# Composed weight blocks moved from a scan to behind it, and another reading order for one down product

## The chip, the cores and the metric

The kernel runs on all 8 cores of one Trainium2 chip. Each core does the same program on its own 4096 x 1024 slice of the input (one of 8 batch entries); there is no traffic between cores. The metric is the device time in microseconds (us) of the slowest core. PE is the matmul engine (TensorE), DVE the vector engine, ACT the scalar engine, POOL is GpSimd, SP is the engine that only issues transfers.

## The reference

Two layers stand one behind the other, each inside a "sandwich" of layernorms. What matters here:

```
x = x + LN(attn(LN(x)));  x = x + LN(ffn(LN(x)))
attn: h = LN(x);  v = h Wv;  o = sigmoid(h Wo);  gates from h Wf, h Wi
      scores = exp(log_i + cumsum(log_f) - ..), causal, rows normalised
      x = x + o * (scores v)
      m = LN(x) W1;  m = square(max(m, 0.01 m));  x = x + m W2        (1024 -> 3072 -> 1024)
ffn:  W1 = sum over the 32 best of 256 experts: w_k A_k B_k           (1024 x 4096)
      W2 = the same for the second matrix                             (4096 x 1024)
      out = gelu(x W1) W2
```

The ffn's W1 doesn't depend on x, so the kernel can compose it whenever PE has time.

## The kernel before

The 4096 rows are 32 tiles of 128 rows. The attention is linear in the state, so it runs as a **scan** over the tiles: step k of 32 (PE's loop, lines 843 to 865) does the numerator `num(k)` into psC, the state update `state(k)` into psC, the v projection of the next tile `proj_v(k + 1)` into psA and the o projection `proj_o(k + 1)` into psB (16 matmuls of 128x512 each). DVE adds biases (`evac_o`, `evac_v`), builds the numerator and the state, and takes the moments of tile k + 6; ACT does the tanh of the gate, normalises tile k + 6, and copies composed blocks out. Every fourth step (k % 4 == 3) also makes the gates of the next four tiles: `gates1` to `gates4` on DVE and ACT, with an exp and a log whose table ACT has to load, between two tanh.

**Composed blocks.** The ffn's W1 comes as 64 blocks. `compose(j)` is 16 matmuls of 128x512 (line 749): `resw` (the scaled A, bf16, made by ACT's `scale_a` at line 1714 from gathered `sga`) times `blk` (the gathered B). ACT's `evac(j)` (line 1744) copies the bank into `wst`, and after each even block `store_pair` stores the last pair to memory; there are two `wst` buffers, so `evac(2p)` waits until the store of pair p - 2 has landed. `blk` has two buffers of 8 blocks each; POOL gathers the next 8 blocks in four pieces behind the first four blocks of the current 8 (`gather_after`, line 546).

`COMPS` (line 26) says how many blocks each step of the scan takes: none in steps 0 and 1, one in steps with k % 4 == 3, two in the others. A first block stands behind `num(k)`, a second one behind `proj_v(k + 1)`. That is 52 blocks (`NLOOP`). In the scan they all use the bank psD, so each waits for the copy of the one before it; the other 12 are done behind the scan (line 866) in three banks in turn (psD and the two halves of psA).

**Behind the scan** the attention's MLP gets its weights. SP loads `w1a` in 8 chunks of 1.5 MB into two buffers `w1st` (lines 399 to 405); the first is issued when the last `proj_o` is done. ACT scales each chunk into `w1a_b` (line 1822) and DVE sums it into `accw` (line 1382). On ACT the order is written out by hand: after each chunk come two `evac`s as long as there are blocks left, and behind chunks 2 to 5 one tile of `rows_of_h2` (line 1800), which waits for POOL's `rstd1` of that tile; blocks that are still left after chunk 7 come last. SP transposes that tile by DMA (line 349) between its loads of chunks. POOL's list here is: the gathers that belong to blocks 48 to 51 (those that weren't done in the scan, lines 597 to 600), four `rstd1`, then the loads of `w2a_b`: pieces 4 and 5 (line 606, after chunk 6 and block 55) and pieces 0 to 3 (line 610, after block 63). They overwrite `blk` and `resw`.

**The MLP** goes in 8 groups of 4 tiles. `up(g)` (line 885) makes 24 products psC/psD/psE, 8 matmuls each; before the first one PE waits for the copies of all 64 blocks and for all 8 chunks. ACT adds the bias (`prel`, line 1849), DVE does the leaky part (line 1455), and the square goes into `mT`: the even ones by ACT (line 1854), the odd ones by DVE (line 1460). `down(u)` for the 4 tiles of the group reads all 24 squares with two matmuls each (line 902). The first of all, `down(0)`, reads squares 16 to 23 first and then 0 to 15, and waits for piece fb // 4 of `w2a_b` at every fourth. During `up(g)` ACT also does `rows_of_h2` of the next group's tiles, which waits until the transpose of the tile two before has landed. POOL adds a bias row to `xr` (`add_b2`, line 566) before `down(0)` ends.

After the MLP come the composition of the ffn's W2 and its two large products (lines 922 and 1051), which the change doesn't touch.

Of the kernel before, what the change touches and what calls it, by code (L numbers as in the profile page):

```python
# [14 lines left out]
S, D, NT = 4096, 1024, 32  # L15
# [7 lines left out]


FIRST = 2
COMPS = [0 if k < FIRST else (1 if k % 4 == 3 else 2) for k in range(NT)]
COMP0 = [sum(COMPS[:k]) for k in range(NT + 1)]
NLOOP = COMP0[NT]

# [33 lines left out]
def build_program():  # L63
# [258 lines left out]
    with nc.Block() as block:  # L322
# [347 lines left out]
        def _(e):  # L670
# [220 lines left out]
            def down(u):  # L891
                g, i = u // 4, u % 4
                if u >= 2:
                    e.wait_ge(s_yb, u - 1)
                order = list(range(24)) if u else list(range(16, 24)) + list(range(16))
                for a, fb in enumerate(order):
                    if i == 0:
                        e.wait_ge(s_sqd if fb % 2 else s_sqa, 12 * g + fb // 2 + 1)
                    if u == 0 and fb % 4 == 0:
                        e.wait_ge(s_w2a[fb // 4], 16)  # L900
                    for n in range(2):
                        mm = e.matmul(psAB[u % 2][:, n * 512:(n + 1) * 512],  # L902
                                      mT[:, fb * 512 + i * 128:fb * 512 + (i + 1) * 128],
                                      w2a_b[:, fb * 1024 + n * 512:fb * 1024 + (n + 1) * 512],
                                      start=(a == 0), stop=(a == 23))
                mm.then_inc(s_f2, 1)
# [3 lines left out]
            for g in range(NG):  # L910
                up(g)
                if g == 0:
                    e.wait_ge(s_b1p, 1)
                for i in range(4):
                    down(4 * g + i)
# [1096 lines left out]
```

## Time and profile before

| | before |
|---|---|
| time, median of 3 runs | 2260.0 us (2256.21 to 2551.43) |
| the profiled execution's own time | 2265.89 us |
| its span on the slowest core | 2264.3 us |
| spans of the 8 cores | 2246.4 to 2264.3 us |
| PE busy | 2176.4 us, 96% |
| DVE / ACT / POOL busy | 1394.7 / 808.6 / 356.9 us |
| PE's share of the chain that ended last | 87% |

PE is busy nearly all the time, so the table alone says only that PE does nothing in 88 us of the span. Where these are has to be read by stage: the scan lies between about 70 and 518 us, the stretch behind it between 518 and 579 us, and the first group of the MLP between 579 and 677 us.

### The profile page before, as it was taken

What the parts mean: (1) busy time and instruction counts of PE and PEld (TensorE: products, weight loads), DVE (VectorE), ACT (ScalarE), POOL (GpSimd) and SP (SyncE); (2) the same over time, 40 slices, a digit from 0 to 9 for tenths busy, and PEclk for the clock granted to TensorE, in tenths of its full rate; (3) what the DMA queues carried; (4) which work ended last, traced back from release to release, by engine and by line L of the source; (5) the groups of instructions that cost most, each with busy time, mean ns of one, the idle gap of its engine ahead of it and who ended that gap; (6) DMA issues with size and microseconds to landing.
All of it is one profiled execution on the core that took longest, in us unless ns stands there. A gap on an engine that the chain in (4) does not pass through costs nothing.

```text
span 2264.3 us, 32349 instructions; the slowest of 8 cores (2246.4 to 2264.3 us)
## 1 busy us (share of the span) xinstructions
PE 2176.4 (96%) x10276; PEld 988.2 (44%) x10276; DVE 1394.7 (62%) x2197; ACT 808.6 (36%) x1091; POOL 356.9 (16%) x443
## 2 busy tenths in 40 slices
PE   6899999998789999999999999999999989999997
PEld 3344444443334444444444444444444434444443
DVE  4667777665656656656655755666566565555564
ACT  4643333324525435434435210144454431111111
POOL 1221222102132322321322411000000000000000
PEclk9999999999899999999999999999999989999999
DMA  9766555539963543543435898463553555545443
GB/s 239 237 174 143 140 142 128 134 102 282 222 154 103 145 132 96 149 135 95 133 117 188 186 194 184 128 148 99 153 121 93 150 140 186 177 156 189 176 162 118
DMA packets 234360, 348.29 MB, mean 154 GB/s; under 512 B 105297, under 2 KB 170833, under 8 KB 227537
## 3 DMA queue, kind: packets, MB, share of 16 engines
q1 hardware_dynamic: 212594, 272.80, 41.0%
q0 software_dynamic: 14688, 56.63, 13.4%
q10 hardware_dynamic: 6912, 16.78, 1.9%
q8 instruction: 87, 1.43, 0.3%
q14 instruction: 79, 0.65, 0.1%
HBM read 252.85 MB, written 109.05 MB: 160 GB/s over the span
## 4 chain that ended last, share of the span: by engine, by line
PE 87%; DMA 7%; DVE 2%; issue 1%; ACT 1%; POOL 1%; SPq 0%; DVEq 0%; ACTq 0%; POOLq 0%
PE psC L922 9%; PE psA L922 9%; PE psD L749 7%; PE psC L885 7%; PE psA L902 7%; PE psB L902 6%; PE psA L1051 6%; PE psC L1051 6%; PE psA L674 5%; PE psB L674 4%; PE psD L885 3%; PE psD L922 3%; PE psE L885 3%; PE psE L922 3%; PE psE L1051 2%; PE psD L1051 2%
## 5 line engine op out<-in xcount | busy, mean ns | idle before, releaser
L530 POOL TENSOR_TENSOR mva<-mva,powc 128x1 f32<-128x1 f32 x64 | 52.5, 820 | 1013.1 <-DVE mva L1166 1013.1
L749 PE MATMUL psD<-blk,resw 128*128 128x512 bf16 x896 | 202.5, 379 | 3.7 <-ACT resw L1714 2.3
L885 PE MATMUL psC<-h2T,w1a_b 128*128 128x512 bf16 x768 | 175.2, 381 | 19.0 <-ACT w1a_b L1822 17.3
L902 PE MATMUL psA<-w2a_b,mT 128*128 128x512 bf16 x768 | 171.7, 383 | 7.1 <-ACT mT L1854 5.8
L1455 DVE SCALAR_TENSOR_TENSOR prel<-prel 128x512 f32<-128x512 f32 x192 | 134.0, 718 | 63.0 <-ACT prel L1849 62.7
L902 PE MATMUL psB<-w2a_b,mT 128*128 128x512 bf16 x768 | 168.4, 379 | 0.0
L749 PEld LDWEIGHTS psD<-blk,resw 128*128 128x128 bf16 x896 | 87.4, 98 | 110.1 <-issue 5.1
L1929 ACT ACTIVATE pb<-pb,mva 128x1024 f32<-128x1024 f32 x32 | 39.7, 1242 | 262.7 <-POOL mva L532 262.7
L885 PEld LDWEIGHTS psC<-h2T,w1a_b 128*128 128x128 bf16 x768 | 75.3, 98 | 111.1 <-issue 23.2
L902 PEld LDWEIGHTS psA<-w2a_b,mT 128*128 128x128 bf16 x768 | 75.4, 98 | 100.8 <-issue 12.2
L674 PE MATMUL psA<-wv_b,hT 128*128 128x512 bf16 x512 | 117.4, 383 | 0.0
L674 PE MATMUL psB<-wo_b,hT 128*128 128x512 bf16 x512 | 115.7, 379 | 0.0
L902 PEld LDWEIGHTS psB<-w2a_b,mT 128*128 128x128 bf16 x768 | 75.1, 98 | 90.6
L922 PE MATMUL psA<-xraw,w1p 128*128 128x512 bf16 x384 | 95.5, 384 | 11.1 <-DVE cu L1480 11.1
L1219 DVE TENSOR_TENSOR ob<-psB,bop 128x1024 f32<-128x1024 f32 x32 | 39.1, 1223 | 98.4 <-PE psB L674 98.4
L885 PE MATMUL psD<-h2T,w1a_b 128*128 128x512 bf16 x384 | 90.7, 379 | 5.0 <-ACT prel L1849 5.0
L922 PE MATMUL psC<-xraw,w1p 128*128 128x512 bf16 x384 | 94.9, 384 | 0.0
L1854 ACT ACTIVATE mT<-prel 128x512 bf16<-128x512 f32 x96 | 60.4, 629 | 93.2 <-DVE prel L1455 93.2
L885 PE MATMUL psE<-h2T,w1a_b 128*128 128x512 bf16 x384 | 90.7, 379 | 0.0
L524 POOL TENSOR_TENSOR mv<-mv,powc 128x2 f32<-128x2 f32 x32 | 45.1, 1409 | 281.8 <-DVE mv L1161 281.7
L1805 ACT ACTIVATE yb<-yb,mvb 128x1024 f32<-128x1024 f32 x32 | 39.7, 1241 | 138.9 <-POOL mvb L532 138.9
L1051 PE MATMUL psC<-w2g,gT 128*128 128x512 bf16 x384 | 87.0, 383 | 0.8 <-ACT pb L1879 0.8
(278 smaller groups left out, 3859.4 us busy)
## 6 DMA issues: line engine op xcount, KB each, us to landing
g_scr<-gst SPq DMA_DIRECT2D x64, 512.0 KB, 3.3
gT<-g_scr SPq DMA_DIRECT2D x16, 2048.0 KB, 8.9
xs<-x SPq DMA_DIRECT2D x32, 512.0 KB, 6.3
xb_scr<-xs SPq DMA_DIRECT2D x32, 512.0 KB, 5.9
xa<-xb_scr SPq DMA_DIRECT2D x32, 512.0 KB, 4.4
xr<-xb_scr SPq DMA_DIRECT2D x32, 512.0 KB, 4.1
xo<-x SPq DMA_DIRECT2D x32, 512.0 KB, 4.1
x_scr<-x SPq DMA_DIRECT2D x32, 512.0 KB, 4.9
```

What stands on the lines that cost most here:

```text
L524: e.tensor_tensor(m[:, 4:6], m[:, 2:4], powc, op=ALU.pow).then_inc(*po.up())
L530: e.tensor_tensor(m[:, 3:4], m[:, 2:3], powc[:, 0:1], op=ALU.pow).then_inc(*po.up())
L674: mm = e.matmul(ps[:, n * 512:(n + 1) * 512], hT[t % 6][:, c * 128:(c + 1) * 128], w[:, c * 1024 + n * 512:c * 1024 + (n + 1) * 512], star ...
L749: mm = e.matmul(cbank(j), resw[:, (i // 4) * 8192 + q * 512 + (i % 4) * 128:(i // 4) * 8192 + q * 512 + (i % 4 + 1) * 128], blk[n % 2][:, ...
L885: mm = e.matmul(fcb[j % 4], w1a_b[:, c * HA + fb * 128:c * HA + (fb + 1) * 128], h2T[g % 2][:, c * 512:(c + 1) * 512], start=(c == 0), sto ...
L902: mm = e.matmul(psAB[u % 2][:, n * 512:(n + 1) * 512], mT[:, fb * 512 + i * 128:fb * 512 + (i + 1) * 128], w2a_b[:, fb * 1024 + n * 512:fb ...
L922: mm = e.matmul(bank[:, 0:n], lhs(i), rhs[:, i * n:(i + 1) * n], start=(first and i == 0), stop=(i == k - 1), skip_group_check=not first)
L1051: mm = e.matmul(bank, lhs(i), rhs(i), start=(first and i == 0), stop=(i == 15), skip_group_check=not first)
L1455: v.scalar_tensor_tensor(pr, pr, 0.01, pr, op0=ALU.mult, op1=ALU.max).then_inc(s_lk, 1)
L1805: a.activation(yb[u % 2], yb[u % 2], AF.Identity, bias=m[:, 4:5], scale=m[:, 3:4]).then_inc(s_yn, 1)
L1854: a.activation(mT[:, (fb - 1) * 512:fb * 512], prel[(i - 1) % 4], AF.Square).then_inc(s_sqa, 1)
L1929: a.activation(t, t, AF.Identity, bias=m[:, 4:5], scale=m[:, 3:4]).then_inc(s_yn5, 1)
```

## The change

Two edits. `COMPS` gives one block instead of two to steps 2 to 11 (new name `LIGHT`); steps 3, 7 and 11 had one already, so seven blocks leave these steps. `NLOOP` falls from 52 to 45, and 19 blocks instead of 12 stand behind the scan. All blocks keep their order, so a block is made by a later step than before. `down(0)` now reads squares 16 to 19, then 0 to 15, then 20 to 23.

```diff
 FIRST = 2
-COMPS = [0 if k < FIRST else (1 if k % 4 == 3 else 2) for k in range(NT)]
+LIGHT = 12
+COMPS = [0 if k < FIRST else (1 if k < LIGHT or k % 4 == 3 else 2) for k in range(NT)]
 COMP0 = [sum(COMPS[:k]) for k in range(NT + 1)]
 NLOOP = COMP0[NT]
...
                 if u >= 2:
                     e.wait_ge(s_yb, u - 1)
-                order = list(range(24)) if u else list(range(16, 24)) + list(range(16))
+                order = list(range(24)) if u else list(range(16, 20)) + list(range(16)) + list(range(20, 24))
                 for a, fb in enumerate(order):
```

## Rows read from the trace of the kernel before

**Rows 1.** The page's slices: busy tenths of PE in 40 equal slices

```profile
PE   6899999998789999999999999999999989999997
```

**Rows 2.** Windows: busy us (count) of PE, PEld, DVE, ACT, POOL; clock, DMA share, GB/s

```profile
182.00:240.00 58.00, 57.82 (x304) 27.17 (x305) 40.71 (x74) 22.55 (x31) 10.52 (x11) 1.00 0.57 137
518.50:562.10 43.60, 42.08 (x192) 18.53 (x192) 25.38 (x25) 25.25 (x20) 10.52 (x9) 1.00 0.99 305
562.10:579.40 17.30, 0.00 (x0) 0.00 (x0) 7.75 (x3) 8.44 (x6) 4.58 (x6) 0.59 1.07 290
579.40:625.30 45.90, 44.23 (x240) 20.31 (x241) 31.22 (x50) 23.07 (x35) 5.14 (x9) 0.97 1.06 201
625.30:646.10 20.80, 13.68 (x49) 4.96 (x48) 8.65 (x7) 3.66 (x5) 4.83 (x2) 0.75 0.73 145
```

**Rows 3.** Waits of PE, 491 to 680 us: total, times, longest

```profile
PE psC L885 <- ACT w1a_b L1822: 17.3, 1, 17.3
PE psA L902 <- ACT mT L1854: 5.8, 2, 3.0
PE psC L885 <- ACT prel L1849: 1.6, 1, 1.6
```

**Rows 4.** Timeline of PE in scan step 5: second block, then o projection

```profile
146.75 3.62 PE L749 MATMUL psD<-blk,resw 128*128 128x512 bf16 x16
150.20 3.62 PE L674 MATMUL psB<-wo_b,hT 128*128 128x512 bf16 x16
```

**Rows 5.** Timeline of DVE in the scan: step 3, then steps 7, 8 and 9

```profile
112.58 0.16 DVE L1190 TENSOR_TENSOR lg<-mn,ln 128x8 f32<-128x8 f32 x1
...
169.45 1.23 DVE L1219 TENSOR_TENSOR ob<-psB,bop 128x1024 f32<-128x1024 f32 x1 [2.95 <-PE psB L674]
...
181.61 1.21 DVE L1219 TENSOR_TENSOR ob<-psB,bop 128x1024 f32<-128x1024 f32 x1
...
197.09 1.22 DVE L1219 TENSOR_TENSOR ob<-psB,bop 128x1024 f32<-128x1024 f32 x1 [4.87 <-PE psB L674]
```

**Rows 6.** Timeline of ACT in scan step 2

```profile
106.52 2.00 ACT L1714 ACTIVATE resw<-sga,sw 128x2048 bf16<-128x2048 f32 x1 [2.62 <-DMA sga<-a1t,idxu]
...
110.48 0.21 ACT L1721 ACTIVATE ln<-ee 128x8 f32<-128x8 f32 x1
```

**Rows 7.** Timeline of ACT behind the scan: chunk 3

```profile
547.24 2.86 ACT L1822 ACTIVATE w1a_b<-w1st,cst_sb 128x3072 bf16<-128x3072 f32 x1 [2.91 <-DMA w1st<-w1a]
```

**Rows 8.** Waits of ACT, 514 to 640 us: total, times, longest

```profile
ACT wst L1744 <- DMA w1c_scr<-wst: 8.8, 3, 6.1
```

**Rows 9.** DMA issues, 557 to 558 us: KB, us from issue to landing

```profile
w1c_scr<-wst ACTq DMA_DIRECT2D x1, 256.0 KB, 10.9
```

**Rows 10.** The tile w2a_b: landing of its six loads, us

```profile
DMA to landing us min/median/max: 14.1/37.0/54.1
```

**Rows 11.** Timeline of PE: first up product, second half of down(0), down(1)

```profile
579.43 5.05 PE L885 MATMUL psC<-h2T,w1a_b 128*128 128x512 bf16 x16 [17.33 <-ACT w1a_b L1822]
...
636.35 9.92 PE L902 MATMUL psA<-w2a_b,mT 128*128 128x512 bf16 x36 [2.83 <-ACT mT L1854]
646.10 10.52 PE L902 MATMUL psB<-w2a_b,mT 128*128 128x512 bf16 x48
```

**Rows 12.** Timeline of POOL: last gather, rstd of h2 tile 0, w2a_b, bias

```profile
518.87 0.95 POOL L542 DMA_INDIRECT blk<-b1t,idxu  x1 [6.39 <-PE psD L749]
538.78 3.71 POOL L530 TENSOR_TENSOR mva<-mva,powc 128x1 f32<-128x1 f32 x1 [18.97 <-DVE mva L1166]
...
576.05 2.99 POOL L610 DMA_DIRECT2D w2a_b<-w2a  x4
...
625.04 5.09 POOL L566 TENSOR_TENSOR xr<-xr,b2bc 128x1024 f32<-128x1024 f32 x2
```

**Rows 13.** Timeline of DVE: square 21, and one square before it

```profile
620.88 0.69 DVE L1460 TENSOR_TENSOR mT<-prel 128x512 bf16<-128x512 f32 x1
...
625.05 2.88 DVE L1460 TENSOR_TENSOR mT<-prel 128x512 bf16<-128x512 f32 x1
```

## The prediction

> **What bounds the kernel now.** I read the page's slices first, to see where PE isn't full; then the windows of those stretches; then PE's waits there; then the timelines of ACT, DVE and POOL for what is late. The slices show PE at nine tenths nearly everywhere, with a dip at the start and one at slices 10 and 11, about 566 to 679 us [rows 1]. The windows split that dip. Up to 562.1 PE composes the 12 blocks almost without a pause. Then for 17.3 us it does nothing, while the DMA share is 1.07. `up(0)` takes 45.9 us and `down(0)` 20.8 us, at mean granted clocks of 0.97 and 0.75 [rows 2]. PE's waits name the causes: 17.3 us for the last scaled chunk of `w1a_b`, 1.6 us for `prel`, and 5.8 us for ACT's squares in `down(0)` [rows 3]. In the scan PE is full: 57.82 of 58 us over steps 8 to 11 [rows 2]. So a block taken out of a scan step can shorten that step, and a block put behind the scan is free as long as it fills the 17.3 us. That is the idea to be weighed.
>
> How much can be had at most: the 17.3 us; the slow clock at the restart, 5.05 us for 16 matmuls where a block's 16 take 3.62, so 1.4 us [rows 4, 11]; 1.6 us in `up(0)`; and in `down(0)` its 20.8 us against 10.4 for the same 48 matmuls in `down(1)` (10.52 by its row, less the 0.16 by which the last laps over the next product), so 10.4 us [rows 2, 11]. Together 30.7 us, 1.4%.
>
> **The scan.** A block costs 150.20 - 146.75 = 3.45 us of PE [rows 4]. Seven fewer: 24.2 us at most. Does something else hold the shorter steps? Step 8 runs from 181.61 to 197.09 on DVE, which idles 4.87 us in it; 3.45 less leave it 1.4 us free. Steps 3, 7 and 11 aren't shortened; there DVE has no gap from 169.45 to 181.61, so it sets the pace already, and it enters them after 2.95 us of idleness, which stays, as the z product still stands right before the o projection [rows 5]. Over four steps DVE's 40.71 us stand against 58 - 3 x 3.45 = 47.6 us, 86% [rows 2]. Tight, but PE stays the longer one.
>
> Only step 2 gives back less. There ACT waits for a gather until 106.52, scales `resw` for 2.0 us, and only then gets to the exp and log of the gates; the log starts at 110.48 [rows 6]. The gather doesn't come earlier. Without the copy of block 1, which stands between, I estimate the log done at 110.2, and DVE's `lg`, at 112.58 before [rows 5], starts at 110.3: 2.3 us saved and not 3.45. The other six give all. The scan ends 2.3 + 6 x 3.45 = **23.0 us earlier**, 1.2 us lost; low bound 15 us, if the DVE chain takes another 1.3 us (nearly all its free time) from each of the six steps; high bound 24.2.
>
> **Behind the scan.** PE's own work is unchanged in sum: it would finish block 63 at 562.1 + 1.2 = 563.3. The load of the first chunk and what hangs on it starts 23 us earlier, so the last chunk, in time for 579.4 before, would be ready at 556.4. Both are before 579.4, and the later one counts. But three waits grow.
>
> First, POOL. The gathers behind blocks 48 to 51 stood in the scan (the last at 518.87) and now stand behind it, ahead of `rstd1` of the first h2 tile. By PE's pace block 51 ends near 519.5, where DVE's moments are ready at 538.7 - 23 = 515.7; so `rstd1` comes some 5 us late, with its 3.71 us [rows 12]. ACT's `rows_of_h2(0)` waits for it, and behind it on ACT stand chunk 3 and the copies of blocks 51 and 52. Chunk 3 waited 2.91 us for its load anyway [rows 7], so the chain of chunks gets some 2 us and not 5.
>
> Second, the copies. ACT does two per chunk, and with three banks PE can be three blocks ahead. PE needs 6.9 us per pair, and chunks 3 to 7 took 579.4 - 547.2 = 32.2 us, 6.4 each, with fewer copies among them [rows 7, 11]. Walking the 19 blocks through this order, with the chunks shifted, PE stands a few times for a total of 3 us and finishes block 63 at about 566.5.
>
> Third, the store. `evac(62)` waits for the store of pair 29, issued at `evac(60)`, about 559.5. The store issued at 557.8 before took 10.9 us [rows 9], and the longest wait of ACT for one was 6.1 us [rows 8]. The new one runs beside the first two loads of `w2a_b`, so I take 10.9 again: 570.4, and a copy. PE waits for copy 64 before `up(0)`: start at **571**. Bounds: 563.3, if stores land in time; 579.4, if the two late pairs wait 4 us longer each. So 579.4 - 571 = **8.4 us gained**.
>
> On that wait the Trainium skill, "DMA: Bandwidth & Descriptors", section "Issuing engines are not separate DMA queues", says that transfers of all issuing engines run on the same 16 DMA engines and interleave. The trace agrees: 256 KB from ACT took 10.9 us among SP's loads [rows 9]. By that rule ACT's own queue being empty helps the store nothing; if it did help, `up(0)` would start at 566.5 and the sum would be 4.5 us more.
>
> **up(0).** After a gap of about 4.5 us instead of 17.3 I give back half of the 1.4 us of slow clock: **0.7 us** (0 to 1.4). The 1.6 us wait for `prel` stays (0 to 1.6 gained): `rows_of_h2` still meets transposes among the loads of `w2a_b`. `up(0)` ends at 571 + 45.2 = 616.
>
> **down(0).** It needs piece 4 at once, and pieces 0 to 3 from 1.7 us later on. Pieces 0 to 3 wait for block 63, so they are issued near 566.5 to 569. Before, four went out from 576.05 to 579.0 and two in the 1.5 us ahead; if the first took the 14.1 us (588.6) and the last the 54.1 us (632.3), the others came every 43.7 / 5 = 8.7 us [rows 10, 12]. Pieces 4 and 5 now go out when chunk 6 is scaled, about 553, and are nearly in when the four start: these land by 566.5 + 4 x 8.7 = 601 to 606, some 10 us before need. The squares: square 21 took DVE 2.88 us and not 0.69, beside POOL's 5.09 us of `add_b2` [rows 12, 13], and with a late transpose this made square 22 ready only at 636.3, 11 us after `up(0)`'s end [rows 11]. These are now read after 20 x 2 matmuls, 8.6 us in, and the transposes are less late since the loads are through. So at most 2 to 3 us of waiting remain, likelier none. I take 10.9 us for `down(0)`: **9.9 gained** (bounds 5, with squares still awaited and the clock down, and 10.4).
>
> The Trainium skill, "GPSIMD Engine Reference", section "Key points", says that POOL shares its SBUF interfaces with DVE and contends with DVE instructions of two SBUF inputs. The trace agrees: 2.88 against 0.69 us [rows 13]. By that rule the slow squares come back in the new order too, since `add_b2` still falls there, and the gain is cover alone; without the rule they would be ready some 4 us sooner, and the sum is the same by both.
>
> **Sum.** 8.4 + 0.7 + 9.9 = **19 us**. Behind `down(0)` PE's products follow at once, as `down(1)` does at 646.10 [rows 11], so the shift lasts to the end. The profiled execution, 2265.9 us with a span of 2264.3, would be 2247; the median of the runs shown is 5.9 lower, so I predict **2241**.
>
> **Rivals.** (a) *Full cover*: stores and gathers are never late, and `up(0)` starts at 563.5 with full clock. For it: PE's pauses behind the scan are small now, 43.6 - 42.1 = 1.5 us [rows 2]. Against: the 6.1 us wait [rows 8]. 15.9 + 1.4 + 1.0 + 10.4 = 28.7: 2231. (b) *`w2a_b` late*: at the old 54.1 us from issue, piece 3, issued near 569, lands at 623, just when it is needed (616 + 6.9); beside the transposes it may cost 5 to 8 us. For: the DMA share of 1.06 throughout `up(0)` [rows 2]. Against: four loads remain of six. 19 - 6.5: 2247. (c) *DVE holds the light steps*: 8 us lost in the scan, by which chunks and blocks come later too: 2249. For: 86%, and a gapless step 7 [rows 5]. (d) *The other side*: ACT's copies hold the chunks. If each of the nine pairs of copies waited 6.1 us for its store, the two new pairs within the chunks would add 2 x 7.2 us with their copies, the last three copies 8, and the five older pairs 5 each above what they wait now: 556.4 + 2 + 14.4 + 8 + 25 = 606. `up(0)` starts 26 us later than now, `down(0)` still gives 9.9: slower by 16, 2276. It decides once `up(0)` starts later than 579.4 + 9.9 = 589, 18 us after my 571. Against it: only three pairs waited at all now, 8.8 us in sum [rows 8].
>
> **How the numbers follow.** Forecast 0.50, (a) 0.20, (b) 0.15, (c) 0.09, (d) 0.06. The range leaves out (d) and the outer edge of (a) and takes in the bounds of the terms: 2228 to 2254. Faster by over 2% (45 us) is out of reach, as 30.7 is all there is: 0.01. Slower by over 2% needs more than (d): 0.02. Within 2%, about what a measurement of this kernel can tell from no change: 0.97.
>
> **What would show it.** The last `proj_o` of the scan ends at 491 (scan right) or at 495 and later (c). Block 63 ends at 563 to 568. PE's wait before `up(0)` is short and names a copy, `wst` L1744, that had itself waited for `w1c_scr`; if it names `w1a_b` L1822, the chunks were late. `down(0)` takes 10.4 to 12 us and names no square; a wait for the DMA of `w2a_b` there is (b). The forecast is wrong if `up(0)` starts outside 563 to 579 or `down(0)` takes over 16 us.

## The result and the profile after

| | before | after |
|---|---|---|
| executions counted | 2256.2 to 2266.5 us | 2245.8 to 2252.7 us |
| ratio after / before, 95% interval | | 0.9946 [0.993, 0.9962] |
| profiled execution / its span | 2265.9 / 2264.3 us | 2246.7 / 2245.2 us |
| PE busy | 2176.4 us, 96% | 2174.3 us, 97% |

The changed kernel takes about 0.0054 x 2260 = 12.2 us less than the one before, where 19 were forecast. In 6 of its 12 executions one die ran at a lower granted clock, and so it was in some executions of most kernels here; the times and ratios are from the other executions.

Raw times of different cores start at different offsets. The table below therefore counts from each core's first block product (block 0) and takes the median over the 8 cores; each entry is worked out from PE's and ACT's timelines of the profiled execution. "Scan ends" is the start of `num(31)`; step 31 still makes one block behind it, so PE makes 13 blocks from there to the end of block 63 before, and 20 after. The last two columns are the sums of ACT's waits from 480 to 600 us for the stores of pairs and for the loads of chunks.

| us | scan ends (`num(31)` starts) | block 63 ends | `up(0)` starts | `up(0)` | `down(0)` | `down(1)` starts | waits: stores | waits: chunks |
|---|---|---|---|---|---|---|---|---|
| before | 419.2 | 468.5 | 488.2 | 45.3 | 19.7 | 553.6 | 1.1 | 26.6 |
| after | 396.7 | 479.0 | 486.1 | 45.0 | 10.4 | 541.7 | 38.6 | 7.8 |

The 11.9 us by which `down(1)` starts earlier are the whole gain, and 9.3 of them are `down(0)`. The scan gives 22.5 us, and of these 2.1 are left when `up(0)` starts. Between the two stands a new column of waits: 38.6 us of ACT for stores.

The page of the changed kernel, busy time and PE's slices (as [rows 1]):

```profile
PE 2174.3 (97%) x10276; PEld 988.0 (44%) x10276; DVE 1394.3 (62%) x2197; ACT 808.2 (36%) x1091; POOL 357.0 (16%) x443
PE   7899999998899999999999999999999999999997
```

The dip at slice 10 (counted from 0) is shallower and the one at slice 11 gone: what was one long gap is now spread over many short ones. The windows of its slowest core, 5 (columns as [rows 2]):

```profile
498.00:578.00 80.00, 68.55 (x304) 29.47 (x304) 38.57 (x27) 36.08 (x29) 15.44 (x14) 0.98 1.01 272
578.00:585.20 7.20, 0.19 (x1) 0.00 (x0) 0.00 (x0) 1.10 (x2) 2.97 (x4) 0.78 1.06 263
585.20:629.60 44.40, 44.36 (x240) 20.44 (x241) 28.91 (x48) 23.27 (x35) 8.26 (x10) 0.96 0.96 185
629.60:640.00 10.40, 10.40 (x50) 4.69 (x49) 5.55 (x6) 3.54 (x5) 1.72 (x1) 1.00 0.32 78
```

Behind the scan PE now stands idle for 11.5 us of 80 while it composes, where it was 1.5 of 43.6; with the gap in front of `up(0)` that is 18.5 us now and was 18.8 [rows 2], so the moved blocks filled no idle time on the whole. No engine is busy for more than half of that stretch but PE, and the DMA engines are full (1.01). `down(0)` runs without a gap at full clock: 10.40 of 10.40 us, against 13.68 of 20.80 at 0.75.

PE's waits on that core from 60 to 700 us (in the form of [rows 3], some lines of the scan left out), and ACT's from 490 to 640 (as [rows 8]):

```profile
PE psA L750 <- ACT wst L1745: 8.4, 5, 4.7
PE psC L886 <- ACT wst L1745: 7.0, 1, 7.0
PE psD L750 <- ACT wst L1745: 3.8, 4, 1.5
PE psC L728 <- DVE vt L1177: 1.8, 4, 0.9
PE psE L713 <- DVE lg L1191: 1.3, 1, 1.3
```

```profile
ACT wst L1745 <- DMA w1c_scr<-wst: 40.9, 8, 9.7
ACT w1a_b L1823 <- DMA w1st<-w1a: 8.5, 2, 4.8
```

PE's waits for `w1a_b` (17.3 us) and for a square (5.8) have both gone. In their place PE waits 12.2 us for copies between blocks and 7.0 before `up(0)`. The copies had themselves waited: 8 times and 40.9 us for the store of the pair two before, where it was 3 times and 8.8 us on the slowest core and 1.1 us on the median one. ACT's timeline shows that nearly every pair has that wait:

```profile
516.26 0.60 ACT L1745 ACTIVATE wst<-psD 128x512 bf16<-128x512 f32 x1 [2.68 <-DMA w1c_scr<-wst]
...
529.83 0.60 ACT L1745 ACTIVATE wst<-psA 128x512 bf16<-128x512 f32 x1 [9.73 <-DMA w1c_scr<-wst]
...
539.72 0.60 ACT L1745 ACTIVATE wst<-psA 128x512 bf16<-128x512 f32 x1 [4.86 <-DMA w1c_scr<-wst]
...
549.51 0.60 ACT L1745 ACTIVATE wst<-psD 128x512 bf16<-128x512 f32 x1 [4.49 <-DMA w1c_scr<-wst]
...
558.24 0.60 ACT L1745 ACTIVATE wst<-psA 128x512 bf16<-128x512 f32 x1 [3.71 <-DMA w1c_scr<-wst]
...
583.67 0.60 ACT L1745 ACTIVATE wst<-psA 128x512 bf16<-128x512 f32 x1 [8.74 <-DMA w1c_scr<-wst]
```

The first and the last of them lie 67.4 us apart, which is seven pairs: 9.6 us for a pair, where PE makes two blocks in 6.9. The issues of that stretch (500 to 590 us, core 5) give the landing times that belong to it: median us from issue to landing of the chunk loads and the stores; and the view of the tile `w1c_scr` gives the stores' least, median and longest:

```profile
w1st<-w1a SPq DMA_DIRECT2D x7, 1536.0 KB, 10.5
...
w1c_scr<-wst ACTq DMA_DIRECT2D x10, 256.0 KB, 9.4
```

```profile
DMA to landing us min/median/max: 6.7/9.4/13.4
```

That is how the ring of two buffers works: the store of a pair is issued behind the first copy of the next pair, and the first copy of the pair after that waits for it. So in this kernel one pair takes as long as one store takes to land, 9.4 us against 9.6 measured. That the pairs would go faster without these waits doesn't follow from it; that is what the runs below ask.

PE's timeline around the end of the blocks and the two down products (as [rows 11]):

```profile
493.13 0.59 PE L728 MATMUL psC<-vt,pm 128*128 128x512 bf16 x2
...
574.58 3.61 PE L750 MATMUL psD<-blk,resw 128*128 128x512 bf16 x16 [0.65 <-ACT wst L1745]
585.24 5.37 PE L886 MATMUL psC<-h2T,w1a_b 128*128 128x512 bf16 x16 [7.04 <-ACT wst L1745]
...
629.63 10.52 PE L903 MATMUL psA<-w2a_b,mT 128*128 128x512 bf16 x48
639.99 10.52 PE L903 MATMUL psB<-w2a_b,mT 128*128 128x512 bf16 x48
```

### The profile page after: what moved, and what is told of

It is laid out like the page before. It is cut to its first block, busy times and chain, and to the rows that moved or that the text cites. A ratio compares the mean times of both kernels' runs of the same rounds, so it can differ in the third digit from the quotient of the medians.

```text
span 2245.2 us, 32349 instructions; the slowest of 8 cores (2236.7 to 2245.2 us)
## 1 busy us (share of the span) xinstructions
PE 2174.3 (97%) x10276; PEld 988.0 (44%) x10276; DVE 1394.3 (62%) x2197; ACT 808.2 (36%) x1091; POOL 357.0 (16%) x443
## 4 chain that ended last, share of the span: by engine, by line
PE 89%; DMA 5%; DVE 2%; issue 1%; ACT 1%; POOL 1%; SPq 0%; DVEq 0%; ACTq 0%; POOLq 0%
PE psC L923 9%; PE psA L923 9%; PE psC L886 7%; PE psA L903 7%; PE psD L750 7%; PE psB L903 6%; PE psC L1052 6%; PE psA L1052 6%; PE psA L675 4%; PE psB L675 4%; PE psD L886 4%; PE psE L886 4%; PE psD L923 4%; PE psE L923 4%; DMA w1c_scr<-wst 3%; PE psE L1052 2%
## 5 line engine op out<-in xcount | busy, mean ns | idle before, releaser
L531 POOL TENSOR_TENSOR mva<-mva,powc 128x1 f32<-128x1 f32 x64 | 46.2, 721 | 986.5 <-DVE mva L1167 986.5
L750 PE MATMUL psD<-blk,resw 128*128 128x512 bf16 x832 | 188.0, 379 | 6.1 <-ACT wst L1745 3.8
L1930 ACT ACTIVATE pb<-pb,mva 128x1024 f32<-128x1024 f32 x32 | 39.7, 1241 | 261.5 <-POOL mva L533 261.5
L750 PEld LDWEIGHTS psD<-blk,resw 128*128 128x128 bf16 x832 | 81.0, 98 | 105.5 <-issue 8.4
L903 PEld LDWEIGHTS psB<-w2a_b,mT 128*128 128x128 bf16 x768 | 75.2, 98 | 90.6
L1220 DVE TENSOR_TENSOR ob<-psB,bop 128x1024 f32<-128x1024 f32 x32 | 39.1, 1223 | 82.3 <-PE psB L675 82.3
L1806 ACT ACTIVATE yb<-yb,mvb 128x1024 f32<-128x1024 f32 x32 | 39.7, 1240 | 134.3 <-POOL mvb L533 134.3
```

What stands on the lines that cost most here:

```text
L531: e.tensor_tensor(m[:, 3:4], m[:, 2:3], powc[:, 0:1], op=ALU.pow).then_inc(*po.up())
L750: mm = e.matmul(cbank(j), resw[:, (i // 4) * 8192 + q * 512 + (i % 4) * 128:(i // 4) * 8192 + q * 512 + (i % 4 + 1) * 128], blk[n % 2][:, ...
L903: mm = e.matmul(psAB[u % 2][:, n * 512:(n + 1) * 512], mT[:, fb * 512 + i * 128:fb * 512 + (i + 1) * 128], w2a_b[:, fb * 1024 + n * 512:fb ...
L1806: a.activation(yb[u % 2], yb[u % 2], AF.Identity, bias=m[:, 4:5], scale=m[:, 3:4]).then_inc(s_yn, 1)
L1930: a.activation(t, t, AF.Identity, bias=m[:, 4:5], scale=m[:, 3:4]).then_inc(s_yn5, 1)
```

## The experiments

The stages of all runs, in the columns of the table above. Ratios are to the kernel before on the same chip.

| kernel | scan ends | block 63 | `up(0)` | `up(0)` takes | `down(0)` | `down(1)` | stores | chunks | ratio |
|---|---|---|---|---|---|---|---|---|---|
| before | 419.2 | 468.5 | 488.2 | 45.3 | 19.7 | 553.6 | 1.1 | 26.6 | 1 |
| after | 396.7 | 479.0 | 486.1 | 45.0 | 10.4 | 541.7 | 38.6 | 7.8 | 0.9946 [0.993, 0.9962] |
| order only | 419.6 | 468.0 | 486.1 | 45.1 | 11.8 | 543.4 | 0.7 | 25.0 | 0.9963 [0.9945, 0.998] |
| blocks only | 396.8 | 479.2 | 486.5 | 44.9 | 16.7 | 548.4 | 38.5 | 7.3 | 1.0001 [0.9985, 1.0016] |
| four buffers | 396.8 | 479.8 | 481.0 | 43.7 | 11.8 | 536.8 | 0.0 | 20.0 | 0.9922 [0.9899, 0.9945] |
| early store | 396.5 | 479.0 | 480.2 | 43.9 | 11.8 | 535.6 | 15.2 | 15.3 | 0.9932 [0.9916, 0.9947] |
| 18 blocks, early store | 400.9 | 481.1 | 482.5 | 43.3 | 11.8 | 537.6 | 3.2 | 24.5 | 0.9916 [0.9887, 0.9945] |
| four buffers, early gathers | 397.5 | 481.2 | 482.4 | 43.8 | 11.8 | 538.7 | 0.0 | 33.5 | 0.9932 [0.9906, 0.9958] |
| early gathers only | 397.1 | 480.2 | 487.3 | 44.8 | 11.0 | 543.5 | 39.7 | 8.1 | 0.9947 [0.9922, 0.9973] |
| 16 blocks behind | 407.8 | 483.0 | 486.9 | 46.0 | 11.8 | 545.0 | 26.5 | 10.5 | 0.9934 [0.991, 0.9958] |
| three copies per chunk | 397.1 | 476.6 | 481.4 | 45.2 | 11.8 | 538.7 | 0.0 | 6.2 | 0.9942 [0.9926, 0.9958] |
| three, then two | 396.3 | 474.8 | 477.0 | 45.1 | 11.8 | 533.4 | 0.0 | 5.2 | 0.9936 [0.991, 0.9961] |
| half chunks | 397.0 | 472.3 | 478.5 | 44.9 | 10.8 | 533.8 | 19.2 | 8.5 | 0.9924 [0.9894, 0.9954] |
| three, then two, early gathers | 397.1 | 474.9 | 477.2 | 44.9 | 11.8 | 533.8 | 0.0 | 5.2 | 0.9928 [0.9903, 0.9954] |
| changed kernel once more | 397.0 | 479.7 | 486.1 | 44.4 | 10.5 | 541.5 | 38.5 | 8.1 | 0.9946 [0.9928, 0.9964] |

How fine the table is can be read from it: "order only" changes nothing ahead of `down(0)`, and its `up(0)` starts at 486.1, not 488.2. So 2 us at that column is what two executions of the same code can differ by. The changed kernel's two rows agree to 0.7 us.

### The two edits apart

The first run undoes the blocks edit, the second undoes the order:

```diff
-COMPS = [0 if k < FIRST else (1 if k < LIGHT or k % 4 == 3 else 2) for k in range(NT)]
+COMPS = [0 if k < FIRST else (1 if k % 4 == 3 else 2) for k in range(NT)]
```

> Only the new reading order of the first down product; the scan keeps its 52 blocks. Theory S (the order alone made nearly all of the gain, and the seven moved blocks only fill a gap that the copies stretch again): first down product 10.4 to 12 us instead of 20.8, up(0) starts where it did before, time 9 to 11 us under before (ratio 0.995 to 0.996), so as fast as the changed kernel within 3 us. Rival T (the two edits are worth about half each, as predicted: 9 for the blocks, 10 for the order, and something else took 7 back): the same 10 us here, and then the blocks alone must give some too. Rival U (w2a_b pieces land later without the move, so the order alone isn't free): down(0) waits for the DMA of w2a_b, gain under 5 us.

```diff
-                order = list(range(24)) if u else list(range(16, 20)) + list(range(16)) + list(range(20, 24))
+                order = list(range(24)) if u else list(range(16, 24)) + list(range(16))
```

> Only the seven moved blocks, with the old reading order. Theory S: up(0) starts within 3 us of before on the median core, so the time is within 3 us of before, or 2 to 5 us under it if the squares that down(0) awaits are less late. Rival T: 8 to 10 us under before. ACT's waits for w1c_scr behind the scan stay at 35 to 41 us as in the changed kernel, since the order has nothing to do with them.

The order alone gives 0.0037 x 2260 = 8.4 us, the blocks alone nothing that the ratio can tell (1.0001). PE's waits on core 0, first with the order alone, then with the blocks alone:

```profile
PE psC L885 <- ACT w1a_b L1822: 17.0, 1, 17.0
PE psA L902 <- DVE mT L1460: 0.9, 1, 0.9
```

```profile
PE psC L886 <- ACT wst L1745: 6.3, 1, 6.3
PE psA L903 <- ACT mT L1855: 4.2, 2, 3.0
```

With the old scan the new order meets the old 17 us wait and a short one for a late square; with the old order the new scan has turned the 17 us into 6.3 and keeps the squares' wait. The order alone came a little under the 9 to 11 us expected; the blocks alone stayed within 3 us of before, as theory S has it. The ratio of both edits together (0.9946) lies within the interval of the order alone, 0.0017 x 2260 = 3.8 us from its middle, and `down(1)` starts 1.7 us earlier in the traces. The one trace of the blocks alone has `down(1)` 5.2 us earlier than before, but that execution was the fastest of the ten counted, and the ratio shows nothing of it. So what the blocks add is not told apart from nothing, and is some 4 us by these ratios.

### The stores' ring

Four buffers behind the scan (two more places in memory that are free by then; pairs go round four slots), so that a copy waits for the store of four pairs before:

```diff
-    wst = [arena(f"wst{p}", 1024, BF16, 196 + 2 * p) for p in range(2)]
+    wst = [arena(f"wst{p}", 1024, BF16, (196, 198, 118, 194)[p]) for p in range(4)]
...
-                if p >= 2 and h == 0:
-                    a.wait_ge(s_cst2[p % 2], 16 * (p // 2))
+                if NTH[p] and h == 0:
+                    a.wait_ge(s_cst2[SLOT[p]], 16 * NTH[p])
```

> The changed kernel with four instead of two buffers for composed pairs behind the scan, so a copy waits for the store of four pairs before and not two. Theory S (one store at a time sets the pace of the pairs there, 9 to 10 us per pair against PE's 6.9): ACT's waits for w1c_scr fall from 36-41 us to under 5 us, block 63 ends near 561 to 566 us, up(0) starts 10 to 15 us earlier (568 to 573 for a core whose first block starts at 95), time 10 to 14 us under the changed kernel, about 2235. Rival D (the DMA engines are full there, share 1.0, and the chunks of w1a would be as late without the store waits): the waits move to the DMA of w1st, up(0) starts within 3 us of the changed kernel, same time.

Or the same two buffers, and each store issued right behind its second copy instead of behind the next pair's first one:

```diff
-                if p >= 1 and h == 0:
+                if h == 0 and 1 <= p <= NLOOP // 2:
                     store_pair(p - 1)
+                if h == 1 and p >= NLOOP // 2:
+                    store_pair(p)
```

> The changed kernel, two buffers, but behind the scan each pair is stored right behind its second copy and not behind the next pair's first one. Theory S: a store now has half a period more before it is awaited, two can be in flight, so the pace per pair is about (9.2 + 5.3) / 2 = 7.3 us; waits of ACT for w1c_scr fall to 10 to 20 us, up(0) starts 8 to 13 us earlier, time 7 to 12 us under the changed kernel. Rival D: no change of time beyond 2 us, waits move to w1st.

Both take away the gap in front of `up(0)`: from block 63's end to `up(0)` it was 7.1 us and is 1.2. `up(0)` gets 1.1 to 1.3 us shorter too, and `down(1)` starts 5 to 6 us earlier. But block 63 ends where it did: 479.8 and 479.0, though the waits for stores went from 38.6 us to 0 and 15.2. So the stores bound the end of the stretch, and something else was ready to hold its middle. Theory S of both expectations missed there: it had `up(0)` 10 to 15 us earlier with four buffers and 8 to 13 with early stores, and it came 5.1 and 5.9 earlier. ACT's waits with four buffers (core 6), and with early stores (core 0):

```profile
ACT w1a_b L1831 <- DMA w1st<-w1a: 21.7, 7, 5.8
ACT h2row L1809 <- POOL mva L537: 7.6, 1, 7.6
ACT h2row L1809 <- DMA h2T<-h2row: 3.7, 1, 3.7
```

```profile
ACT wst L1745 <- DMA w1c_scr<-wst: 14.8, 5, 7.2
ACT w1a_b L1825 <- DMA w1st<-w1a: 14.8, 5, 5.7
```

The time went to the loads of the chunks, and with four buffers 7.6 us to POOL's `rstd1`, which stands behind the moved gathers. In the changed kernel ACT waited for POOL here for 0 to 1.4 us, by core; it came to that row late itself.

### POOL's order, and how many blocks

The gathers of blocks 48 to 51's turn wait for block 47 only, so that they leave POOL before `rstd1`; with four buffers, and by itself:

```diff
-                    e.wait_ge(s_cmm, j + 1)
+                    e.wait_ge(s_cmm, min(j + 1, 48))
```

> Four buffers for the pairs behind the scan, as in e3, and the four gathers behind blocks 48 to 51 all wait for block 47 alone, so that POOL issues them at once and gets to the moments of the first h2 tile about 10 us sooner. In e3 the store waits were gone, but block 63 still ended at 479 us after the first block's start, as ACT then waited 7.6 us for POOL's result of h2 tile 0 and for transposes and chunks behind it. Theory G (what the store waits hid is POOL's list: gathers ahead of rstd1): that 7.6 us wait goes to 0 to 2 us, block 63 ends 5 to 8 us earlier (471 to 474), up(0) starts likewise, time 4 to 8 us under e3, ratio to before about 0.989 to 0.990. Rival D (the DMA engines are full and chunks and transposes are late anyway): block 63 within 2 us of 479, the wait moves to the DMA of w1st or h2T, same time as e3.

> The changed kernel with two buffers, only the four gathers wait for block 47 alone. Theory S+G (the store waits and POOL's list lie in parallel and either holds the copies): nothing is won, block 63 within 2 us of 479, ACT's waits for w1c_scr stay at 35 to 41 us, time within 2 us of the changed kernel. Theory G alone: block 63 5 us earlier and 5 us less.

With four buffers the wait for POOL falls to 0.7 us, and the one for chunks rises by as much and more (core 6):

```profile
ACT w1a_b L1831 <- DMA w1st<-w1a: 33.9, 8, 7.1
ACT h2row L1809 <- POOL mva L537: 0.7, 1, 0.7
```

Block 63 doesn't come earlier (481.2, where theory G had 471 to 474). By itself the edit changes nothing (0.9947), as expected: the wait lies under the stores' waits.

Then fewer moved blocks, with LIGHT = 10 and early stores (18 blocks behind the scan) and with LIGHT = 7 (16):

> LIGHT 10 (46 blocks in the scan, 18 behind it, so that a chunk is followed by the two blocks of one pair and not by halves of two pairs), two buffers, and behind the scan each pair is stored right behind its second copy. Then nearly two periods lie between a store and the copy that awaits it. Theory S: ACT's waits for w1c_scr are under 5 us with two buffers too, up(0) starts at 480 to 482 as with four buffers, time within 2 us of e3. Rival (early stores only help as in e4): waits of 13 to 18 us, time within 2 us of e4.

> The changed kernel with LIGHT 7 instead of 12: four blocks leave the scan and not seven, 16 stand behind it. Theory S (a pair behind the scan costs 9 to 10 us while the store sets the pace, against 6.9 us of PE): the scan ends 12 to 13 us earlier than before, each pair fewer behind it saves 9.5 us against 10.4 us that the scan loses from the changed kernel's 22, so up(0) starts within 3 us of the changed kernel and the time is within 3 us of it. Rival (a best point between): 4 to 8 us under the changed kernel, since up(0) then waits for neither copies nor chunks for long.

With 18 blocks and early stores ACT waits 3.2 us for stores and 24.5 for chunks, and block 63 still ends at 481.1: once more the time goes to the chunks. Four moved blocks bring `up(0)` to 486.9, about as seven do and as theory S has it. From the start of `num(31)` to block 63 it is 49.3 us with 12 blocks behind the scan, 75.2 with 16 and 82.3 with 19: 6.5 us for each of the first four that were moved and 2.4 for each of the other three. PE's work would make it 3.45 for each, so PE doesn't set the length of that stretch.

### Two copies per chunk

ACT's hand-written order has two copies behind each chunk. So with the stores out of the way a pair can't go faster than a chunk. Four buffers, and three copies behind every chunk; and three behind chunks 0 to 3 only, then two:

```diff
-                for _ in range(2):
+                for _ in range(3 if c < 4 else 2):
```

> Four buffers as in e3, and on ACT three copies of blocks after each chunk of w1a instead of two. In all versions with 18 or 19 blocks behind the scan block 63 ended 479 to 483 us after the first block's start, whatever wait was taken away: waits for stores 39 us, or POOL 8 and w1st 20, or w1st 33. Theory C (the copies are chained to the chunks, two per chunk, so eight chunks carry 16 blocks at the chunks' pace of 8 to 9 us, and the last three blocks come behind the last chunk): with three per chunk the copies run ahead of PE, PE composes at its own 3.45 us, block 63 ends at 468 to 473, up(0) starts at 470 to 475, time 6 to 9 us under e3, ratio 0.988 to 0.990. Rival D (the DMA engines are full and whatever is awaited comes late, blocks included): block 63 within 3 us of 479, same time as e3, and PE waits for the gathers of blk.

> The kernel of e10 once more, since the chip of its run gave one die a lower clock throughout. On the other die block 63 had ended at 477 us after the first block's start, with only 0.9 us of waits for copies and 2.7 to 5.1 us for the last gathers, and up(0) at 482, waiting 4.9 us for the last chunk. Theory C (copies chained to the chunks held PE): with a full clock block 63 ends at 469 to 474, and the last chunk, which now stands behind three copies each time, sets up(0) at 473 to 478: 3 to 8 us earlier than e3's 481 at most; ratio 0.990 to 0.992. Rival D (the DMA engines are full, all comes late): block 63 at 479 and the same time as e3 (0.9922).

> Four buffers, three copies after each of chunks 0 to 3 and two after chunks 4 to 7. Theory C: the early chunks carry 12 blocks, so PE isn't held, and the late chunks aren't held by copies that wait for PE: block 63 at 470 to 474 and the last chunk scaled by 472, up(0) at 472 to 476, 5 to 9 us under e3 (ratio 0.988 to 0.990). Rival D: up(0) at 479 or later, e3's time.

The first run of the three copies gave no ratio; the second is the one in the table. Now block 63 moves, though less than expected (469 to 474, and 470 to 474): 476.6 and 474.8. With three copies throughout the last chunk is late instead, and PE waits 4.8 us for it before `up(0)`. With three and then two `up(0)` starts at 477.0, 9.1 us before the changed kernel's. What is left for PE from 488 to 575 us there (core 0):

```profile
PE psA L754 <- DMA blk<-b1t,idxu: 5.3, 1, 5.3
PE psC L890 <- DMA h2T<-h2row: 2.5, 1, 2.5
PE psD L754 <- ACT wst L1753: 0.9, 1, 0.9
```

PE has waited for copies for 0.9 us in place of 12.2. The gathers of the last eight blocks, which moved behind the scan with their blocks, are the next wait. PE's timeline on that core:

```profile
493.93 0.59 PE L732 MATMUL psC<-vt,pm 128*128 128x512 bf16 x2
...
542.31 5.23 PE L754 MATMUL psA<-blk,resw 128*128 128x512 bf16 x16 [5.29 <-DMA blk<-b1t,idxu]
...
568.10 3.62 PE L754 MATMUL psD<-blk,resw 128*128 128x512 bf16 x16
```

With them this stretch can be added up: 568.10 + 3.62 - 493.93 = 77.8 us, and 20 blocks of 3.45 are 69.0, `num(31)` 0.4, the wait for the gathers 5.3, the slower block behind it 5.23 - 3.62 = 1.6 and the copy 0.9, together 77.2. So in this version nothing holds PE there but the gathers.

### The load on the DMA engines

Chunks 2 to 7 loaded at half their width, first with four buffers, then with two, and with two again. The kernel leaves out six halves of eight chunks, three eighths of `w1a` (the 43% of the expectations are three of the seven chunks that are loaded behind the scan), so its results aren't the reference's:

```diff
-                e.dma_start(w1st[c % 2], w1a_d[c * 128:(c + 1) * 128, :]).then_inc(s_w1st[c % 2], 16)
+                e.dma_start(w1st[c % 2][:, 0:1536], w1a_d[c * 128:(c + 1) * 128, 0:1536]).then_inc(s_w1st[c % 2], 16)
```

> Four buffers and two copies per chunk as in e3, but chunks 2 to 7 of w1a are loaded only to half (columns 0 to 1535; the other half of the buffer keeps what chunks 0 and 1 left), so this leaves out 43% of the loads of w1a, and the results of the MLP are not the reference's. Theory C (chunk pace sets the copies): the pace of chunks falls to ACT's own 5.5 us or PE's 6.9 us per pair, block 63 ends at 469 to 473, up(0) likewise, time 6 to 9 us under e3. If the pace is set by something that isn't the chunks' loads (POOL's 8 us wait, transposes), block 63 stays at 475 or later.

> The changed kernel with two buffers and the same half loads of chunks 2 to 7 (so it leaves out 43% of the loads of w1a). It asks whether the stores are slow in themselves or only among the loads. Theory C with the stores slowed by the loads: with fewer bytes a store lands in 5 to 7 us instead of 9 to 10, ACT's waits for w1c_scr fall under 20 us, block 63 at 470 to 474. Rival (a store takes 9 us whatever is beside it, and with one in flight sets the pace by itself): waits stay at 35 to 40 us, block 63 at 478 to 480, time within 2 us of the changed kernel.

> The kernel of e12 once more, for the same reason: two buffers, and chunks 2 to 7 of w1a are loaded only to half, which leaves out 43% of the loads of w1a. On the undisturbed die ACT's waits for w1c_scr were 17 to 24 us and not 39, and block 63 ended at 471 to 476. If the stores are slow because of the loads beside them (C with loads), the same again on all cores: block 63 at 470 to 474, up(0) 7 to 12 us earlier than the changed kernel's 486, time 7 to 12 us under it (ratio 0.9895 to 0.9915). If that was a matter of the chip, the waits are 35 us again and the time is that of the changed kernel.

The first two runs gave no ratio. In the third the ring, the copies and POOL's list are those of the changed kernel, and block 63 ends at 472.3 instead of 479.0, with half the waiting for stores (19.2 us against 38.6). Its chunks' landings and ACT's waits on core 0, and the landings of `w1c_scr` on core 4 (least, median, longest, as above):

```profile
w1st<-w1a SPq DMA_DIRECT2D x6, 768.0 KB, 7.2
```

```profile
ACT wst L1745 <- DMA w1c_scr<-wst: 22.2, 6, 9.0
```

```profile
DMA to landing us min/median/max: 2.4/7.7/10.7
```

So the load of the chunks is a part of why the stores land late: 7.7 us in the median against 9.4 on core 5 of the changed kernel, with a DMA share that is still 0.90 to 1.10 (core 0, 500 to 560 us). The part that is left out costs 6.7 us at block 63, the difference between this kernel and the changed one. Whether that came by the stores or by the chunks, which land sooner too (7.2 us against 10.5), this run doesn't separate, and its ratio, 0.9924, is short of the 0.9895 to 0.9915 expected.

### Both, and the changed kernel beside it

"Three, then two" with the early gathers, and the changed kernel again on the same chip:

> e14 (four buffers, three copies after chunks 0 to 3, two after the rest) with the four last gathers waiting for block 47 alone, as in e7. In e10b and e14 PE's waits for copies behind the scan were gone (0.9 us) and one wait of 4.6 to 8.1 us for the gathers of blk had taken their place, which the move put behind the scan. Theory C: the gathers start up to 10 us sooner, that wait falls to 0 to 3 us, block 63 ends at 470 to 473, up(0) at 471 to 475, 12 to 15 us earlier than the changed kernel's 486; time 10 to 15 us under the changed kernel on the same chip. Rival D (full DMA engines: gathers issued sooner only slow the chunks): block 63 and up(0) within 2 us of e14's 475 and 477.

> The changed kernel itself on the chip of e15, so that the two are compared beside each other; up(0) at 486 after the first block's start, down(0) 10.4 us, ratio to before 0.993 to 0.996, as on record.

PE's waits on core 0 of the first:

```profile
PE psA L754 <- DMA blk<-b1t,idxu: 4.9, 1, 4.9
PE psC L890 <- ACT wst L1753: 1.2, 1, 1.2
PE psD L754 <- ACT wst L1753: 0.9, 1, 0.9
```

The earlier issue leaves the wait for the gathers at 4.9 us, where theory C had 0 to 3. Counted from block 0, in the median of the cores, POOL issues the last gather at 419.8 instead of 426.4 us, and the block that waits for them starts at 445.5 instead of 444.9: they land later by as much as they are issued earlier. The ratios are 0.9928 and 0.9946 with overlapping intervals, though `down(1)` starts 7.7 us earlier in the traces (533.8 against 541.5). About half of that is found again in the time. In the profiled execution, 2251.6 us against 2246.7, more than all of it is lost again behind the start of `down(1)`, where the two programs are alike: 1614.3 us to the end on the median core against 1604.6. It isn't so in "three, then two": 1605.6 us there, and its profiled execution took 2238.0 us, 8.7 less than the changed kernel's 2246.7, which is about what its `down(1)` is earlier (8.3). But its other executions took up to 2263 us, so its ratio shows less.

No version is shown to beat the changed kernel by an interval. By their ratios the best are "18 blocks, early store" (0.9916) and "four buffers" (0.9922), 19 and 18 us under the kernel before, and by `down(1)` in the traces it is "three, then two"; these don't agree, and which is best is open.

## Why the prediction was right or wrong

**The scan: right.** 23.0 us were forecast, 22.5 are measured. The price per block holds, and PE waits for DVE's `vt` for 1.8 us in all. In step 2 the log does come too late:

```profile
112.47 0.17 DVE L1191 TENSOR_TENSOR lg<-mn,ln 128x8 f32<-128x8 f32 x1 [2.40 <-ACT ln L1722]
```

PE waits 1.3 us for `lg` on this core, about the 1.2 us that step 2 was to lose; by core it differs (0.6 us on core 0, none on core 7). Rival (c) fell.

**Behind the scan: wrong, and it is the step that failed.** Forecast was block 63 some 4.4 us later than before and `up(0)` 8.4 earlier; measured are 10.5 later and 2.1 earlier (486.1 against 488.2, and no gain by the ratio of the blocks alone). The chunks, which were to be ready 21 to 23 us earlier, were 16.5 earlier (the last was scaled 486.9 us behind block 0 before and 470.4 after, median of the cores), and still ahead of block 63. Its three waits one by one:

- *First, POOL*: the moved gathers did hold POOL, but at no cost in this kernel. `rstd1` ran at 524.13 us and ACT got to it only at 530.39. The 7.6 us wait shows up once the stores are out of the way.

```profile
524.13 0.59 POOL L531 TENSOR_TENSOR mva<-mva,powc 128x1 f32<-128x1 f32 x1
```

- *Second, copies*: 3 us of waits were forecast, 12.2 came. I walked the pairs through ACT's order at the pace of the chunks, 6.4 us each [rows 7, 11], and let a copy wait only for its block. The copies stood behind the stores' waits.
- *Third, the store*: I took the right time for a landing (10.9 us [rows 9]; measured 9.4 in the median) and charged it once, to `evac(62)`. It is due at every pair, since in a ring of two buffers the landing time is the time of the pair. Before, three pairs only waited [rows 8], which I read as slack of the stores; it was slack of the pairs, as ACT waited 26.6 us for chunks, and stores landed under that cover. The moved blocks brought their stores into a stretch whose DMA engines were full already [rows 2]. This is the step that failed: the landing was charged once, where ACT waited for one eight times, 40.9 us in sum.

This is the mechanism of rival (d), to which I gave 0.06 because "only three pairs waited at all now". It came at a smaller size than priced there: `up(0)` gained nothing rather than losing 26 us, because the waits for stores replaced those for chunks (26.6 us down to 7.8) instead of adding to them. The experiments add that the stores weren't alone. Taking their waits away won back the 5.9 us of the gap before `up(0)` and no more; chunks, tied to the copies two by two in ACT's list, held the middle to within 1 us of the same time. Stores off the path and the copies untied from the chunks together moved block 63 by 4.2 us.

On the stores the Trainium skill, "DMA: Bandwidth & Descriptors", section "Issuing engines are not separate DMA queues", has all engines' transfers share 16 DMA engines. The runs agree: with SP's chunks at half their size ACT's stores land in 7.7 us and not 9.4, and its waits for them fall from 38.6 to 19.2 us. I had used that rule for one store and not for the ring.

**The clock and up(0): wrong in its reason, at small cost.** 0.7 us was forecast, 0.3 measured, which is less than such a stage differs by between two executions of the same kernel (45.0 and 44.4). Half of the slow clock was to be given back with the shorter gap; none was. The first 16 products of `up(0)` took 5.37 us behind 7.04 us of waiting and 5.05 behind 17.33 [rows 11], so the shorter gap buys nothing.

**down(0): right.** 10.9 us forecast, 10.4 measured, 9.3 gained against 9.9. The loads of `w2a_b` land in time, so rival (b) fell:

```profile
DMA to landing us min/median/max: 14.2/26.5/37.8
```

The slow squares did come back beside POOL's `add_b2`, and the order covers them:

```profile
626.23 2.89 DVE L1461 TENSOR_TENSOR mT<-prel 128x512 bf16<-128x512 f32 x1
...
635.80 0.69 DVE L1461 TENSOR_TENSOR mT<-prel 128x512 bf16<-128x512 f32 x1
```

**The sum.** 8.4 + 0.7 + 9.9 = 19 us against 2.1 + 0.3 + 9.3 = 11.7 by stages and 12.2 by the ratio. Nearly all that is missing is the first term. That also sorts the two edits: what was taken to be worth half is worth little, and the reading order is the gain.

What stays open: how the time between the scan and block 63 would divide between chunks, POOL's `rstd1` and transposes once the stores are out of the way and two copies still follow each chunk, as with four buffers. A third buffer for the chunks wasn't tried.

## What to carry to other kernels

Work that is moved into an idle gap brings its transfers with it. Before filling the gap, look at the DMA share of that stretch: at 1.0 it isn't idle, only PE is. A wait on a ring of n buffers is paid once per item and not once; if, as here, an item's store is issued behind the first copy of the next, an estimate is the landing time under the load of that place divided by n - 1, against the pace of the producer (shown here for two buffers, 9.6 us by 9.4; with four, 9.4 / 3 is far under the 6.9 us of PE, and the waits were gone). And the cheap edit is to read what is late last: 8.4 us of the time here came from reordering one list, with the late work itself left as it was.

## What the runs showed of the hardware

- A 256 KB store from ACT landed in 6.7 to 13.4 us (core 5 of the changed kernel) beside chunk loads, at a DMA share of 1.01. The gathers of POOL issued between 500 and 580 or 590 us took 18.5 us in the median in the changed kernel (core 5) and 7.5 in the one before (core 7); from 500 to 530 us the DMA share was 0.93 in the changed kernel and 0.78 in the one before.
- The restart of PE cost about the same behind 4.7 us of waiting as behind 17.3: 16 matmuls took 5.30 us behind 4.71 us, 5.37 behind 7.04 and 5.05 behind 17.33, and 3.62 at full clock; the clock granted in the 7.2 us in front of `up(0)` was 0.78 of full speed on the mean. The eight waits of 0.65 to 1.47 us between blocks cost nothing of that kind: the 16 matmuls behind each took 3.61 us.

```profile
530.58 5.30 PE L750 MATMUL psA<-blk,resw 128*128 128x512 bf16 x16 [4.71 <-ACT wst L1745]
...
550.25 3.61 PE L750 MATMUL psD<-blk,resw 128*128 128x512 bf16 x16 [1.47 <-ACT wst L1745]
```

- Four gathers whose last was issued 6.6 us earlier landed no earlier for PE, at a DMA share of 0.95 (core 0, 505 to 560 us; 0.94 in the kernel with the later issue): the wait was 4.9 us against 5.3.
